# Second layer's attention: the two query halves of the value product on two column strips of 64, with two accumulator banks

## What was changed

The stationary operand `vs` gets 64 columns, of which 9 hold values and the rest stay zero. The first query half is summed on partitions 0 to 63, the second on partitions 64 to 127 of one bank, and the two are issued one behind the other; the call of `step` that stood between them stands behind them. There are two such banks, one for even and one for odd pairs. The copy out takes 128 partitions of 512 elements, where it took 9 of 1024, and there are four stores where there were two.

```diff
+    COLS, HALVES = 64, 2
+    HALF = SEQ // HALVES
...
-        vs = [m.sb(f"vs{s}", [P, QT * VW]) for s in range(2)]
+        vs = [m.sb(f"vs{s}", [P, QT, COLS]) for s in range(2)]
-        out = m.sb("out", [VW, 2, 2, GRP])
+        out = m.sb("out", [P, 2, HALF])
-        O = m.ps("O", [P, 2, GRP])
+        O = [m.ps(f"O{s}") for s in range(2)]
...
-                    eng.dma_start(ctx_dram[bass.ds(n, 1)].rearrange("o d t -> (o d) t"), out[0:AD, s].rearrange("p a t -> p (a t)")).then_inc(stored[s], 16)
-                    eng.dma_start(sum_dram[bass.ds(n, 1)], out[AD:VW, s].rearrange("p a t -> p (a t)")).then_inc(stored[s], 16)
+                    for j in range(HALVES):
+                        lo, at = COLS * j, slice(j * HALF, (j + 1) * HALF)
+                        eng.dma_start(ctx_dram[bass.ds(n, 1), :, at].rearrange("o d t -> (o d) t"), out[lo:lo + AD, s]).then_inc(stored[s], 16)
+                        eng.dma_start(sum_dram[bass.ds(n, 1), at], out[lo + AD:lo + VW, s]).then_inc(stored[s], 16)
...
+                fills += [(t[:], 0.0) for t in vs]
...
-                    nc.gpsimd.tensor_copy(vs[s][:], Vh[:, bass.ds(n * (QT * VW), QT * VW)]).then_inc(*pool.does("v"))
+                    mine = Vh[:, bass.ds(n * (QT * VW), QT * VW)].rearrange("p (t e) -> p t e", e=VW)
+                    nc.gpsimd.tensor_copy(vs[s][:, :, 0:VW], mine).then_inc(*pool.does("v"))
...
-                            if again:
-                                eng.wait_ge(*b_dve.did(n - 1, "out"))
-                        for half in range(2):
-                            if half:
-                                step(t * STEPS + 2)
-                            last = nc.tensor.matmul(O[0:VW, half], vs[s][:, t * VW:(t + 1) * VW], pt[:, t % 2, half * GRP:(half + 1) * GRP],
+                            if again2:
+                                eng.wait_ge(*b_dve.did(n - 2, "out"))
+                        for j in range(HALVES):
+                            last = nc.tensor.matmul(O[s][COLS * j:COLS * (j + 1), 0:HALF], vs[s][:, t], pt[:, t % 2, j * HALF:(j + 1) * HALF],
                                                     start=(t == 0), stop=(t == QT - 1))
                         last.then_inc(*b_pe.does(f"v{t}"))
+                        step(t * STEPS + 2)
...
-                    nc.vector.tensor_copy(out[:, s], O[0:VW]).then_inc(*b_dve.does("out"))
+                    nc.vector.tensor_copy(out[:, s], O[s][:, 0:HALF]).then_inc(*b_dve.does("out"))
```

More of the change, by code:

```diff
@@ L1308, in attn_heads @@
         pool = Steps(m.sem("pool"), "v")
-        LOADS = 6
+        LOADS, STORES = 6, 2 * HALVES
         def run(eng, maxima, weights):
@@ L1337, in _ @@
             def _(eng):
-                eng.wait_ge(ready, 6)
+                eng.wait_ge(ready, 8)
                 def load(n, s):
@@ L1362, in _ @@
                 for s in range(2):
-                    eng.wait_ge(stored[s], AN // 2 * 32)
+                    eng.wait_ge(stored[s], AN // 2 * STORES * 16)
             @block.gpsimd
@@ L1498, in weights @@
                     if again2:
-                        eng.wait_ge(stored[s], (n - s) * 16)
-                    nc.vector.tensor_copy(out[:, s], O[0:VW]).then_inc(*b_dve.does("out"))
+                        eng.wait_ge(stored[s], (n - s) * (STORES * 8))
+                    nc.vector.tensor_copy(out[:, s], O[s][:, 0:HALF]).then_inc(*b_dve.does("out"))
                 run(eng, maxima, weights)
```

## What the kernel has to compute

```python
q, k, v = (proj(W) for W in (W_Q, W_K, W_V))          # [B, 16, S, 8], B = 4, S = 1024
q = q * cos + _rotate_half(q) * sin
k = k * cos + _rotate_half(k) * sin
scores = jnp.einsum('bhqd,bhkd->bhqk', q, k) / math.sqrt(HEAD_DIM)
attn = jax.nn.softmax(scores, axis=-1)
ctx = jnp.einsum('bhqk,bhkd->bhqd', attn, v)
```

## The kernel as it stood

| | us |
|---|---|
| median of three runs (lowest, highest) | 6377.39 (6369.41, 6378.62) |
| span of the profiled execution | 6373.1 |
| TensorE matmul busy | 5100.8 (80%) |
| VectorE busy | 3096.2 (49%) |
| ScalarE busy | 2177.1 (34%) |
| value product L1414, 2048 records | 1007.6 |
| first and last start of the value product | 2530.4 and 4093.7 |
| TensorE busy in 200 us of the stage, 3000 to 3200 (granted clock 1.00) | 191.47 |
| VectorE busy in the same 200 us | 106.22 |

### One profiled run, no edit

How to read it: one execution, slowest core, us unless ns; L and a number is a source line. 1 busy time by engine, 2 the same in 40 slices (tenths; PEclk the granted TensorE clock), 3 DMA queues, 4 the chain that set the end, 5 groups by cost and what they waited for, 6 DMA issues and landing times. The chain is left out here.

```text
span 6373.1 us, 86017 instructions
## 1 busy us (share of the span) xinstructions
PE 5100.8 (80%) x25843; PEld 3025.0 (47%) x25843; DVE 3096.2 (49%) x6165; ACT 2177.1 (34%) x3399; POOL 1894.4 (30%) x1796
## 2 busy tenths in 40 slices
PE   5999999999999856999999999899972221663996
PEld 2888888888888532111111111166640011551342
DVE  4555555555555564555555555321137660224662
ACT  4444444443444314333333333233332210222114
POOL 1666666666666214000000000000004317444000
PEclk7999999999999977999999999889985556995997
DMA  1000000000000002000000000000000002661000
GB/s 39 1 1 1 1 1 1 1 1 1 1 1 1 1 13 85 15 13 15 13 15 13 15 13 15 25 1 0 0 3 0 0 14 58 188 178 43 0 0 17
DMA packets 139988, 127.96 MB, mean 20 GB/s; under 512 B 24648, under 2 KB 123505, under 8 KB 139249
## 3 DMA queue, kind: packets, MB, share of 16 engines
q1 hardware_dynamic: 127488, 105.66, 5.8%
q0 software_dynamic: 8192, 12.63, 1.0%
q10 hardware_dynamic: 4080, 6.31, 0.3%
HBM read 100.84 MB, written 23.69 MB: 20 GB/s over the span
## 5 line engine op out<-in xcount | busy, mean ns | idle before, releaser
L1414 PE MATMUL l1h_O<-l1h_pt,l1h_vs 128*9 128x512 f32 x2048 | 1007.6, 594 | 26.6 <-ACT l1h_pt L1466 26.6
L1476 DVE TENSOR_REDUCE l1h_mx<-l1h_first 128x1 f32<-128x512 f32 x1024 | 690.0, 689 | 488.0 <-PE l1h_first L1391 487.2
L1466 ACT ACTIVATE l1h_pt<-l1h_second 128x1024 f32<-128x1024 f32 x512 | 517.0, 1022 | 978.1 <-PE l1h_second L1424 978.1
L780 POOL TENSOR_TENSOR l0s_Al<-l0s_An,l0e_level 128x512 f32<-128x512 f32 x448 | 576.3, 1304 | 170.0 <-DVE l0s_An L666 122.3
L683 DVE TENSOR_TENSOR l0s_W<-l0s_B,net_eye 128x512 f32<-128x512 f32 x384 | 262.1, 689 | 620.1 <-PE l0s_B L426 620.1
L1377 POOL COPY l1h_vs<-l_Vh 128x72 f32 (+1 forms) x64 | 15.5, 243 | 1526.5 <-PE l1h_O L1414 1526.4
L1391 PE MATMUL l1h_first<-l1h_ks,l1h_qs 72*128 72x512 bf16 x1024 | 399.1, 390 | 21.0 <-DMA l1h_ks<-attn_k 19.5
L426 PEld LDWEIGHTS l0s_B<-l0s_U,l0s_Al 128*128 128x128 f32 x3072 | 372.2, 192 | 80.8 <-issue 80.1
L605 ACT ACTIVATE l0s_U<-l0s_C 128x512 f32<-128x512 f32 x384 | 229.3, 597 | 485.5 <-PE l0s_C L426 485.5
L1391 PEld LDWEIGHTS l1h_first<-l1h_ks,l1h_qs 72*128 72x128 bf16 x1024 | 98.1, 96 | 615.1 <-DVE l1h_mx L1476 495.2
L426 PE MATMUL l0s_B<-l0s_U,l0s_Al 128*128 128x128 f32 x3072 | 374.6, 275 | 0.8 <-DVE l0s_U L683 0.8
(11 more groups left out here) (545 smaller groups left out, 8909.9 us busy)
## 6 DMA issues: line engine op xcount, KB each, us to landing
l2e_w<-in_sparse_w SPq DMA_DIRECT2D x256, 128.0 KB, 2.3
l2e_wo<-in_sparse_wo SPq DMA_DIRECT2D x128, 128.0 KB, 2.9
l1h_qs<-attn_q SPq DMA_DIRECT2D x192, 48.0 KB
l1h_ks<-attn_k SPq DMA_DIRECT2D x192, 48.0 KB
sparse_y<-l2e_y SPq DMA_DIRECT2D x128, 64.0 KB, 1.9
attn_k<-l1p_part SPq DMA_DIRECT2D x40, 128.0 KB, 2.3
attn_q<-l1p_part SPq DMA_DIRECT2D x24, 128.0 KB, 2.3
net_XT<-in_xT SPq DMA_DIRECT2D x1, 2048.0 KB
```

The costliest lines, as they stand in the source:

```text
L780: nc.gpsimd.tensor_tensor(Al[l % 2][:, hs[j], :], An[s][:, hs[j], :], over_heads(masks["level"][:, l * P:(l + 1) * P], 4), ALU.mult).then_ ...
L1414: last = nc.tensor.matmul(O[0:VW, half], vs[s][:, t * VW:(t + 1) * VW], pt[:, t % 2, half * GRP:(half + 1) * GRP], start=(t == 0), stop=(t ...
L1466: nc.scalar.activation(pt[:, t % 2].rearrange("p (a b) -> p a b", a=2), second[t % 2][:], ACT.Exp, scale=float(AD) ** -0.5).then_inc(*b_ac ...
L1476: nc.vector.tensor_reduce(mx[:, u // 2, u % 2:u % 2 + 1], first[u % BANKS][:], AX, ALU.max).then_inc(*a_dve.does(f"m{u}"))
```

## A guess before measuring

The prediction took TensorE to bound the second layer's attention. Savings of 64 x (5 x 0.21 + 3 x 0.32) = 128 us led to an expected 6245 us, between 5960 and 6410.

## On the chip

The edit saved 4.3% of the run time.

The kernel now takes 6102.68 us (6100.31 to 6106.25, four runs) against 6377.25 us for the kernel before, measured beside it: a ratio of 0.9572, 95% interval 0.9559 to 0.9586, 275 us less. The whole difference lies in the stage of the change. The copies of `O`, one for each of the 64 pairs, began from 2554.1 to 4094.3 us before and begin from 2546.8 to 3814.9 us now. Divided by 63 that is 24.45 us for a pair before and 20.13 us now, and 64 x 4.32 us is 276 us.

What follows compares the result with a forecast made beforehand.

Steps and rivals of the forecast that it cites:

- TensorE sets the pace in the stage: Second layer's attention: TensorE's score units, score products and value product set the key tile's repeat time, 3.21 us before the change.
- Four passes on two strips take 1.39 us: Value product: only one half's second pass overlaps the other's first; three slots and a load, 0.32 us less per tile.
- full overlap: Value product, other case: strips overlap fully, 0.86 us for four passes, a tile 2.46 us, the kernel 5975 us.
- Two changes between bf16 and f32 products fewer: Key tile on TensorE: putting the halves together saves two of four changes of product type, 0.2 us.
- unit b: Score unit of the next key tile, after a; forecast to wait until about 1.19 us after c, where 0.86 would do.
- the maximum of c: Maximum of a key tile's third score unit: starts 0.43 us after c, takes 0.67 us, and holds up b.
- the forecast for no overlap: Full key tile, strongest way to slower: strips do not overlap, only the later b remains; 3.32 us per tile.
- That order alone, without overlap, would cost 35 us: Whole kernel in the strongest slower case: no overlap, only the later b remains, 6412 us; slower had chance 0.24.
- a fifth full tile: Each head: the forecast counted five full tiles, each 0.21 us shorter, and three without a split, each 0.32 us shorter.
- Second accumulator bank and four stores off the path: Accumulator and output stores: the second bank and four stores for two were claimed to lie off the path.

## Review

### Why the prediction missed the size

The main cause of the outcome is that the passes of the two halves (an f32 product is recorded as two passes) run side by side on their strips. The four passes of a key tile take 1.01 us with the change back to bf16, as long as one half alone takes on a strip of 64. With the halves issued together but on one strip the kernel took 6471.82 us; with the strips (and the operand, copy and stores that belong to them) and the same order and one accumulator it took 6107.38 us. The strips are worth 364 us; the new order by itself, on one strip, costs 93 us. With the strips, but a score unit put back between the halves, the kernel took 6291.34 us: a half that stands alone gains nothing.

- **TensorE sets the pace in the stage: right.** What was saved on it, less what was lost in waits and to the clock, shows in the time: 4.32 us in each of 64 pairs.
- **Four passes on two strips take 1.39 us, since passes are issued in order and only the second of one half can overlap the first of the other: wrong, and this is the step that failed.** In the first 20 ns of a product two passes run already, and all four end within 1.08 us of the start; eight passes in a row take 1.87 us to the next product, 0.94 us for four. The sum by the term of 1.39 us gave 128 us; the measured gain is 275 us. The forecast's other case, full overlap with 2.46 us for a tile, names what happened: a full tile takes 2.51 us.
- **Two changes between bf16 and f32 products fewer, but unit b (the next score unit) must wait for the maximum of c, the unit just before: right.** In the timeline b starts 1.18 us behind c; 1.19 was forecast. With the order changed alone the tile takes 3.31 us, and the forecast for no overlap was 3.32.
- **That order alone, without overlap, would cost 35 us: too little.** It cost 93 us. The transposes at the end of a pair wait for the last maxima; before, half a value product stood behind the last unit and covered part of that wait, which was 0.64 us a pair. Without it the wait is 1.7 us.
- **Full overlap would give 5975 us: too much by 128 us.** Two things took that back, and the forecast has neither. First, the granted clock fell from 1.00 to 0.50 behind that wait in 35 of 63 pairs, so that eight passes took up to 3.6 us instead of 1.94. With six products in the wait that nothing reads it stayed at 1.00, and the kernel took 59 us less than without them. Second, the end of the pair itself: from the value product of tile 5 to that of tile 6 it is 4.09 us (3025.63 to 3029.72) where it was 3.69 (3012.65 to 3016.34). The forecast counts this as a fifth full tile, 0.75 us shorter with full overlap (2.46 for 3.21); only four tiles of a pair have three units. So 1.15 us a pair, by estimate 74 us in all, was to be saved here and was waited away. The two come to 133 us, near the 128 that are missing.
- **Second accumulator bank and four stores off the path: right for the bank.** With one bank the kernel took 6107.38 us, the same within the intervals. The stores were not tried alone.

The measured time lies inside the stated range only because the range reached down to the case of full overlap.

The Trainium skill ("TensorE: Matmul & The Clock Gate", Part 3) says that products on distinct column groups run concurrently; this trace agrees, with four passes in 1.08 us. One line of the same part says that a weight load overlaps running products only when its row group differs, though the part also names a background weight buffer for loads pulled ahead. Against that line the measurement decides: all operands lie on the same 128 rows, and the four loads of a tile, 136 ns each at the median, lie within 0.20 us, in which the first two passes already run.

What stays open: why the clock fell at 35 pairs and not at the other 28, with the same wait of 1.7 us ahead. Shown is only that it fell at none when products that nothing reads shortened the wait to 0.4 us. With the transposes behind the last value products, where the longest wait was 1.03 us, the kernel took 6054.32 us, and the clock still fell at 18 places, at the one shown only after 2 us of work behind the wait.

### What to carry to other kernels

A product with few output columns on a busy TensorE can share its time with a second one, as here: put their outputs on different column strips and issue them with nothing between. Before moving anything away from between two products, look what it covered: here half a value product hid the wait for a chain of small VectorE operations, and the chain came to light as soon as that half was moved away: the transposes waited 1.7 us with the halves together, on one strip too, and 0.6 us with the halves apart. A new idle gap on TensorE has to be counted with the clock behind it, not by its own length alone.

### What the runs showed of the hardware

- The two passes of an f32 product (0.43 us each for 512 columns) do not stand in the way of a neighbour on another strip: two passes run from the start and the other two behind them, 1.08 us for all four, although each half is one call in the program.
- A half on a strip of 64 alone between bf16 products takes 1.01 us, against 0.96 us with 9 columns before; the median weight load took 136 ns instead of 89.
- An idle time of 1.7 us on TensorE preceded a granted clock of 0.50 at 35 of 63 pairs, where eight passes took up to 3.6 us instead of 1.94; with products in the wait and 0.4 us left of it, it did so at none, and in the kernel before, with waits of at most 0.7 us, the clock stayed at 1.00. Where the longest wait was 1.03 us, the clock still fell at 18 places.
- With a score unit between the halves the next pair's first unit waited 0.75 us for the load of its keys (45.3 us in 60 waits): the load, issued behind the last score pair, is close to the path.
